# A graph network's counting sort: four counters, whole-chunk one-hots and ranks by key comparison

## The chip, the cores and the metric

One core of one Trainium2 chip. The metric is the device time of one execution in microseconds. Engines: PE (TensorE) for matmuls, DVE (VectorE), ACT (ScalarE), POOL (GpSimd, which here issues the indirect DMAs), SP (SyncE, which issues plain DMAs).

## What is computed

Four graph layers over 12,500 nodes and 412,500 edges (`src`, `dst`, sorted by `dst`), each behind a layer norm and a ReLU and added to `x`:

```python
# L0: weighted sum of the source rows, then a linear layer
ft = segment_sum(h[src] * edge_weight, dst);  x = x + ft @ W.T + b
# L1: edge features pooled by SOURCE node (sum, max, mean), then a small MLP
seg_sum = segment_sum(edge_attr, src);  seg_max = segment_max(edge_attr, src)
h1 = concat([seg_sum, where(cnt > 0, seg_max, 0), seg_sum / max(cnt, 1), u[batch]])
x = x + relu(h1 @ W1 + b1) @ W2 + b2
# L2: relation-typed messages hw[etype, src], mean by dst, mixed with the node's own row
# L3: attention over the edges of a dst node (leaky ReLU, softmax, weighted sum, elu)
```

The edges come sorted by `dst`, but L1 pools by `src`. So the kernel sorts the 32 edge features by source itself, and that sort is what the change rewrites.

## The kernel before

The padded edges lie as 128 partitions of J = 3240 columns, walked in NCH = 54 chunks of L = 60 columns. The stages run one after the other, each in its own block with its own semaphores: the layer norm and tables; the weighted sum over the first third of the chunks, whose spare time counts the edges of each source; the sort; the weighted sum over the rest, whose spare time counts the edges of each dst and pools the sorted rows; L1's MLP; the relation layer; the attention layer. In nearly all of them POOL issues one indirect DMA per column (128 rows, one of each partition).

A key (source node) is split into `low` = key & 127 and `high` = key >> 7 (HT = 98 values). A matmul of the one-hot of low (128 edges x 128) with the one-hot of high (128 x 98) adds the counts of a column's 128 keys into a 128 x 98 table in PSUM. In `gathered_layer` with `counts` (lines 383 to 400 on the DVE, 640 to 658 on PE) this gives the number of edges of each source, and from it `first_src`, the place of a source's first row. POOL's `gather` there waits (line 360) for PE to have passed its first matmul (line 644), and that waits for the DVE's zeroed tile `zero_b` (line 457).

In `scatter_by_source` each column is handled alone, in a chain over the engines that the semaphores keep in order: the DVE makes low and high (lines 791, 792); PE transposes low (880); ACT copies the transpose twice (825, 826); PE adds the column to the running table pC (859) and ACT snapshots it into `counts` (816); PE looks up each edge's count by lowT x counts (862, fp32); for edges of one column that share a key, PE finds pairs of equal low (873), the DVE masks them to lower partitions (`mask`, 751) and PE adds those with the same high to the look-up (867); the DVE picks each edge's entry (`pick`, 757). When a chunk's 60 columns are picked, `hand_on` (764) writes `place_i`. ACT copies the features of the chunk into rows with their key (831, 834), from what SP loaded (715). POOL's `issue` (719 to 730) then waits for the rows and the places of the chunk and issues 60 indirect DMAs, each of which scatters 128 rows of 33 floats to `by_src`. At its 16th DMA it waits until the chunk before has landed and gives that row and place buffer free (`rows_used`, 730). Ahead of the first chunk POOL issues 60 gathers for the next stage (`gather_lead`, 165).

Of the kernel before, what the change touches and what calls it, by code (L numbers as in the profile page):

```python
# [22 lines left out]
I32 = mybir.dt.int32  # L23
ALU = mybir.AluOpType
# [17 lines left out]
def build(nc, x, src, dst, etype, weight, attr, W0, b0, u, W1, b1, W2, b2, Wr, attn_l, attn_r, out, L):  # L42
# [11 lines left out]
    assert NCH % 6 == 0 and HT % TG == 0 and L % 2 == 0 and NP > N  # L54
# [13 lines left out]
    by_src = nc.dram_tensor("by_src", [EP + 2, A + 1], F32, kind="Internal").ap()  # L68

    ctx = ExitStack()  # L70
    with ctx:
# [41 lines left out]
        stat = sb("stat", [P, 4, HT])  # L113
        src_all = sb("src_all", [P, J + 2 * L], I32)
# [138 lines left out]
        def gathered_layer(kind, table, width, rows_out, c0, c1, index, counts=None, pooled=False, weights=None,  # L253
# [10 lines left out]
            with ExitStack() as c:  # L264
# [24 lines left out]
                if counts:  # L289
# [6 lines left out]
                    zero_b = sb(f"{NAME}_zero_b", [P, P], BF16, c)  # L296
# [83 lines left out]
                def _(dve):  # L380
# [160 lines left out]
                    if counts:  # L541
                        steps = Steps(dve, place_steps)
                        dve.wait_ge(counted, 1)
                        v.tensor_copy(count[:], C[:, 0:HT]).then_inc(count_ready, 1)
# [94 lines left out]
                if counts:  # L639
                    @block.tensor  # L640
                    def _(pe):
                        mm = nc.tensor.matmul
                        pe.wait_ge(zeroed, 1)
                        mm(C[:, 0:HT], zero_b[:], zero_b[:, 0:HT], start=True, stop=False, skip_group_check=True)
# [10 lines left out]
                        mm(C[:, 0:HT], zero_b[:], zero_b[:, 0:HT], start=False, stop=True, skip_group_check=True).then_inc(counted, 1)  # L655
# [7 lines left out]
        def scatter_by_source(lead_chunk):  # L663
# [5 lines left out]
            AHEAD = 4  # L669
            with ExitStack() as c:  # L670
# [3 lines left out]
                def sem(name):  # L674
                    return semaphore(f"sort_{name}", c)

                feat = slots("feat", [P, L, A])
                row = slots("row", [P, L, A + 1])
                place = slots("place", [P, L])
                place_i = slots("place_i", [P, L], I32)  # L680
                parts_i = sb("sort_parts_i", [P, 2, L], I32, c)
                parts = sb("sort_parts", [P, 2, L], F32, c)
                low = slots("low", [P, P], BF16, 4)
                high = slots("high", [P, HT], BF16, 6)
                lowT = slots("lowT", [P, P], BF16, 4)
                lowTf = slots("lowTf", [P, P], F32, 4)
                before = slots("before", [P, P], BF16, 4)
                counts = slots("counts", [P, HT])
                junk = slots("junk", [P, HT])
                ident_b = sb("ident_b", [P, P], BF16, c)  # L690
                pT = [ps(f"pT{s}", [P, 1024], BF16, c) for s in range(2)]
                pS = [ps(f"pS{s}", [P, 512], F32, c) for s in range(2)]
# [4 lines left out]
                (rows_ready, rows_used, split, parted, onehot, turned, turned_copied, same_low, before_ready, summed,  # L697
                 counted, copied, placed, place_ready, cleared, issuing) = (
                    sem(n) for n in ("rows_ready", "rows_used", "split", "parted", "onehot", "turned", "turned_copied",
                                     "same_low", "before_ready", "summed", "counted", "copied", "placed", "place_ready",  # L700
                                     "cleared", "issuing"))
                primed = sem("primed")
                block = phase(c)
                PIECES = 10 if L % 20 == 0 else L // 2
                PIECE, EVERY = L // PIECES, L // 2 // PIECES
                END = NCH * L

                @block.sync
                def _(sp):
                    with sp.Fori(0, NCH // 2) as i:  # L710
                        for s in range(2):
                            at = (2 * i + s) * L

                            sp.wait_ge(rows_ready, 2 * i + s + 1)
                            sp.dma_start(feat[s][:], attr.rearrange("(p j) f -> p j f", p=P)[:, bass.ds(at, L), :]).then_inc(loaded[s], 16)

                @block.gpsimd
                def _(pool):
                    def issue(k, s, n):

                        pool.wait_ge(rows_ready, k + 3)
                        pool.wait_ge(place_ready, k + 2)
# [8 lines left out]

                    for n in range(3):
# [12 lines left out]
                def _(dve):  # L745
                    v = nc.vector

                    def mask(t, q):

                        dve.wait_ge(same_low, t + AHEAD)  # L750
                        v.tensor_tensor(before[q % 4][:], pS[q % 2][:, 0:P], below_b[:], ALU.mult).then_inc(before_ready, 1)  # L751

                    def pick(t, q, s):

                        dve.wait_ge(summed, t + AHEAD)
                        dve.wait_ge(placed, t - 1 + AHEAD)
                        v.tensor_tensor_reduce(out=junk[q % 2][:], in0=pG[q % 3][:, 0:HT], in1=high[q % 6][:], scale=1.0, scalar=0.0,
                                               op0=ALU.mult, op1=ALU.add, accum_out=place[s][:, q:q + 1]).then_inc(placed, 1)

                    def hand_on(k, t, s):  # L760
# [810 lines left out]
```

## Time and profile before

| | us |
|---|---|
| median of 3 runs | 17329.31 (17328.6 to 17329.87) |
| the profiled execution | 17329.82 |
| its span, first to last instruction | 17328.1 |

| engine | busy, share of the span |
|---|---|
| POOL | 12829.9 us, 74% |
| DVE | 7653.9 us, 44% |
| ACT | 4262.8 us, 25% |
| PE | 3949.3 us, 23% |

The sort lies between 1513 us (its first gather on POOL) and about 5712 us. In the rows below a group by line reads: line, engine, operation, output<-input, shapes, count | busy us, mean ns of one | idle time just before them and what ended it. "issue" means that the engine waited for nothing that the profile shows.

### The profile page before, as it was taken

Reading aid. Unit: us, or ns where it says so; the run is one execution under the profiler, and the core shown is the slowest. Engines: PE = TensorE matmul, PEld = TensorE weight load, DVE = VectorE, ACT = ScalarE, POOL = GpSimd, SP = SyncE. Lnnn points to the kernel's source line nnn. Section 1 sums busy time; section 2 is a strip of 40 time slices with the busy share of each in tenths; the row PEclk is TensorE's granted clock in tenths of the full one; section 3 lists DMA queues with packets and bytes.
Section 4 is the critical chain, followed back from the end, with each engine's and each line's share of the span. In section 5 each row is a group of like instructions: output and inputs, shape, how many; then the busy total and the mean of one; then the engine's idle time right before and its main releaser. Section 6 shows DMA issues by size and latency. Waiting matters only on the chain. (4 is left out here: it accounts for less than half of the span.)

```text
span 17328.1 us, 124954 instructions
## 1 busy us (share of the span) xinstructions
PE 3949.3 (23%) x27624; PEld 3277.1 (19%) x27624; DVE 7653.9 (44%) x21407; ACT 4262.8 (25%) x11114; POOL 12829.9 (74%) x13464
## 2 busy tenths in 40 slices
PE   1225777777776010111410000000010000000001
PEld 1114665566565010011300000000010000000001
DVE  6777666666665677777511111111141222222223
ACT  0003444444444223222311111111110011111111
POOL 6777777777777677777667777777777777777776
PEclk9999555555555555555755555555555555555555
DMA  2211101101100233333322212221222222222222
GB/s 77 54 49 47 28 25 28 28 25 28 28 25 23 95 109 116 111 112 109 100 70 53 53 49 54 53 53 49 53 47 42 51 55 55 55 50 55 55 55 49
DMA packets 577820, 984.93 MB, mean 57 GB/s; under 512 B 308592, under 2 KB 360529, under 8 KB 541777
## 3 DMA queue, kind: packets, MB, share of 16 engines
q0 software_dynamic: 430432, 388.76, 11.9%
q10 hardware_dynamic: 34560, 436.30, 6.3%
q1 hardware_dynamic: 112368, 155.91, 3.2%
q14 instruction: 436, 3.56, 0.1%
q8 instruction: 24, 0.39, 0.0%
HBM read 458.57 MB, written 521.52 MB: 57 GB/s over the span
## 5 line engine op out<-in xcount | busy, mean ns | idle before, releaser
L363 POOL DMA_INDIRECT rel_G<-rel_table,rel_idx x3240 | 3068.0, 947 | 1083.7 <-issue 987.1
L725 POOL DMA_INDIRECT by_src<-sort_row,sort_place_i x3240 | 3138.1, 969 | 987.4 <-issue 987.4
L363 POOL DMA_INDIRECT att_G<-att_table,att_idx x3240 | 3056.9, 943 | 992.7 <-issue 992.7
L363 POOL DMA_INDIRECT lead_rows<-h_table,wsum_idx x3120 | 2960.1, 949 | 1084.7 <-issue 950.2
L862 PE MATMUL pG<-sort_counts,sort_lowTf 128*128 128x98 f32 x6484 | 2166.0, 434 | 0.0
L862 PEld LDWEIGHTS pG<-sort_counts,sort_lowTf 128*128 128x128 f32 x6484 | 1654.6, 312 | 0.0
L516 DVE SCALAR_TENSOR_TENSOR rel_Gf<-rel_Sf,rel_keep_first,rel_Gf 128x64 f32<-128x64 f32 x54 | 18.1, 334 | 3548.3 <-ACT rel_Gf L606 3548.3
L751 DVE TENSOR_TENSOR sort_before<-pS,below_b 128x128 bf16<-128x128 f32 x3242 | 943.5, 291 | 1279.2 <-PE pS L873 1156.2
L492 DVE TENSOR_TENSOR_SCAN att_near<-att_near,er_in 128x60 f32<-128x60 f32 x54 | 19.1, 354 | 3008.1 <-DMA att_G<-att_table,att_idx 3008.1
L652 PE MATMUL wsum_C<-wsum_high,wsum_low 128*128 128x98 fp8e4 x6480 | 563.7, 282 | 3431.6 <-DVE wsum_high L400 3431.6
L825 ACT COPY sort_lowT<-pT 128x128 bf16<-128x128 bf16 x3240 | 860.6, 266 | 1332.8 <-PE pT L880 1276.8
L652 PEld LDWEIGHTS wsum_C<-wsum_high,wsum_low 128*128 128x128 fp8e4 x6480 | 522.8, 142 | 3472.4 <-issue 3472.4
L859 PE MATMUL pC<-sort_high,sort_low 128*128 128x98 bf16 x3242 | 891.0, 275 | 761.3 <-ACT sort_counts L816 749.0
L606 ACT COPY rel_Gf<-rel_G 128x3840 f32<-128x3840 f32 x54 | 359.7, 6661 | 2828.4 <-DMA rel_G<-rel_table,rel_idx 2828.4
L880 PE MATMUL pT<-ident_b,sort_low 128*128 128x128 bf16 x3240 | 914.2, 282 | 275.2 <-DVE sort_high L792 250.0
L1023 PE MATMUL pR<-ident,att_tail 128*66 128x128 f32 x2 | 0.7, 436 | 4233.4 <-DVE att_fk L958 4233.4
L873 PE MATMUL pS<-sort_lowT 128*128 128x128 bf16 x3241 | 952.8, 294 | 0.0
L1023 PE MATMUL pR<-ident,rel_tail 128*64 128x128 f32 x2 | 0.7, 431 | 4111.0 <-DVE rel_fk L958 4111.0
L399 DVE TENSOR_TENSOR wsum_low<-iota_b,wsum_parts 128x3840 fp8e4<-128x3840 bf16 x216 | 896.0, 4148 | 13.1 <-DVE wsum_parts L391 13.1
L867 PE MATMUL pG<-sort_high,sort_before 128*128 128x98 bf16 x3243 | 895.1, 276 | 0.0
L826 ACT CAST sort_lowTf<-pT 128x128 f32<-128x128 bf16 x3240 | 883.2, 273 | 0.0
L792 DVE TENSOR_SCALAR sort_high<-iota_b,sort_parts 128x98 bf16<-128x98 bf16 x3240 | 878.8, 271 | 0.0
(388 smaller groups left out, 12097.8 us busy)
## 6 DMA issues: line engine op xcount, KB each, us to landing
scan_att<-att_S ACTq DMA_DIRECT2D x54, 1980.0 KB, 6.7
scan_wsum<-wsum_S ACTq DMA_DIRECT2D x54, 1920.0 KB, 6.4
scan_pool<-pool_S ACTq DMA_DIRECT2D x72, 1440.0 KB, 5.2
scan_rel<-rel_S ACTq DMA_DIRECT2D x54, 1920.0 KB, 6.5
pool_row<-by_src SPq DMA_DIRECT2D x36, 1485.0 KB
sort_feat<-in_attr SPq DMA_DIRECT2D x54, 960.0 KB
by_src<-sort_row,sort_place_i POOLq DMA_INDIRECT x3240
rel_G<-rel_table,rel_idx POOLq DMA_INDIRECT x3240
```

Source lines behind the costliest of these rows:

```text
L363: pool.indirect_dma_start(out=G[s][:, j, :], out_offset=None, in_=table, in_offset=bass.IndirectOffsetOnAxis(ap=idx[s][:, j:j + 1], axis=0 ...
L399: v.tensor_tensor(low[b][:], iota(P), part(0, P), ALU.is_equal, saturate=False)
L652: last = mm(C[:, 0:HT], low[g % NB][:, j, :], high[g % NB][:, j, :], start=False, stop=False, skip_group_check=True)
L725: pool.indirect_dma_start(out=by_src, out_offset=bass.IndirectOffsetOnAxis(ap=place_i[s][:, j:j + 1], axis=0), in_=row[s][:, j, :], in_off ...
L751: v.tensor_tensor(before[q % 4][:], pS[q % 2][:, 0:P], below_b[:], ALU.mult).then_inc(before_ready, 1)
L792: v.tensor_scalar(high[q % 6][:], iota_b[:, 0:HT], parts[:, 1, q:q + 1], None, ALU.is_equal).then_inc(onehot, 1)
L826: a.copy(lowTf[q % 4][:], pT[q % 2][:, 0:P]).then_inc(turned_copied, 1)
L859: mm(pC[:, 0:HT], low[q % 4][:], high[q % 6][:], start=False, stop=False, skip_group_check=True).then_inc(counted, 1)
L862: mm(pG[q % 3][:, 0:HT], lowTf[q % 4][:], counts[q % 2][:], start=True, stop=False, skip_group_check=True)
L867: mm(pG[q % 3][:, 0:HT], before[q % 4][:], high[q % 6][:], start=False, stop=True, skip_group_check=True).then_inc(summed, 1)
L873: mm(pS[q % 2][:, 0:P], lowT[q % 4][:], lowT[q % 4][:], start=True, stop=True).then_inc(same_low, 1)
L880: nc.tensor.transpose(pT[q % 2][:, 0:P], low[q % 4][:], ident_b[:]).then_inc(turned, 1)
```

## The change

In the sort, columns 4g to 4g + 3 of a chunk make one step (STEPS = 15 a chunk), and each belongs to its own counter: four tables of 98 columns side by side in one bank of PSUM, filled from a base that adds, for counter w, the counts of the counters before it. The one-hots `low`, `high` and `lowT` of a whole chunk are made by one DVE instruction each; lowT comes from a byte copy of all low parts, which SP broadcasts to all partitions, instead of PE's transposes. The rank of an edge among the edges of its column is the number of lower partitions with the same key: SP loads, for each partition, the keys of the 128 partitions before it (from `key_rows`, with 128 rows of -1 ahead), the DVE compares and adds. PE per step does four bf16 updates and four fp32 look-ups, ACT one snapshot of 392 columns. The row buffers lie in H, and rows are filled in four pieces. The stage before counts into four tables in turn, and at its start makes and stores the 16-bit keys and 8-bit low parts.

```diff
+            # first weighted-sum stage, SP
+                    if counts and by == "src":
+                        by_chunk = lambda a: a.rearrange("p (k j) -> p k j", k=NCH)
+                        sp.wait_ge(rows_made, 1)
+                        sp.dma_start(key_rows[:, 0:P, :].rearrange("k p j -> p k j"),
+                                     none16[:].unsqueeze(1).to_broadcast([P, NCH, L])).then_inc(rows_stored, 16)
+                        sp.dma_start(key_rows[:, P:2 * P, :].rearrange("k p j -> p k j"), by_chunk(key16)).then_inc(rows_stored, 16)
+                        sp.dma_start(low_rows.rearrange("k p j -> p k j"), by_chunk(low8)).then_inc(rows_stored, 16)
+                        sp.wait_ge(rows_stored, 48)
+            # first weighted-sum stage, DVE, ahead of the zeroed tile
+                    if counts and by == "src":
+                        v.memset(none16[:], -1)
+                        v.tensor_copy(key16, src_all[:, 0:J])
+                        v.tensor_scalar(low_i, src_all[:, 0:J], 127, None, ALU.bitwise_and).then_inc(keys_made, 1)
+                        dve.wait_ge(keys_made, 1)
+                        v.tensor_copy(low8, low_i).then_inc(rows_made, 1)
                     if counts:
                         v.memset(ones[:], 1.0)
                         v.memset(zero_b[:], 0.0).then_inc(zeroed, 1)
...
+                        if by == "src":
+                            v.tensor_reduce(count[:], C[:, 0:SW * HT].rearrange("p (w h) -> p h w", w=SW), AX, ALU.add).then_inc(count_ready, 1)
+                            v.tensor_copy(streams[:], C[:, 0:SW * HT].rearrange("p (w h) -> p w h", w=SW))
...
                                 for j in range(HL):
-                                    last = mm(C[:, 0:HT], low[g % NB][:, j, :], high[g % NB][:, j, :],
+                                    w = (g * HL + j) % SW
+                                    last = mm(C[:, w * HT:(w + 1) * HT], low[g % NB][:, j, :], high[g % NB][:, j, :],
...
+            # sort: tiles
+                low = sb("sort_low", [P, L, P], BF16, c)
+                high = sb("sort_high", [P, L, HT], BF16, c)
+                lowT = sb("sort_lowT", [P, L, P], F32, c)
+                keys = sb("sort_keys", [P, P * L], I16, c)
+                lows = sb("sort_lows", [P, P * L], U8, c)
+                parts = ps("sort_parts", [P, 512], c=c)[:, 0:3 * L].rearrange("p (m j) -> p m j", m=3)
...
+            # sort: SP, per chunk k
+                            sp.wait_ge(ranked, k + 1)
+                            sp.dma_start(keys[:].unsqueeze(1), earlier_keys[:, bass.ds(k, 1), :]).then_inc(keys_loaded, 16)
+                            sp.dma_start(lows[:].unsqueeze(1), every_low[:, bass.ds(k, 1), :]).then_inc(keys_loaded, 16)
+
+                            sp.wait_ge(rows_ready, k + 1)
+                            sp.dma_start(feat[s][:], ...).then_inc(loaded[s], 16)
...
+            # sort: DVE
+                    def one_hots(k):
+                        dve.wait_ge(ranked, k + 1)
+                        v.tensor_scalar(parts_i[:, 0, :], src_all[:, bass.ds(k * L, L)], 127, None, ALU.bitwise_and)
+                        v.tensor_scalar(parts_i[:, 1, :], src_all[:, bass.ds(k * L, L)], 7, None, ALU.logical_shift_right)
+                        v.tensor_copy(parts[:, 2, :], src_all[:, bass.ds(k * L, L)]).then_inc(split, 1)
+                        dve.wait_ge(split, k + 1)
+                        v.tensor_copy(parts[:, 0:2, :], parts_i[:]).then_inc(parted, 1)
+                        dve.wait_ge(parted, k + 1)
+                        dve.wait_ge(updated, STEPS * k + 1)
+                        part = lambda m, w: parts[:, m, :].unsqueeze(2).to_broadcast([P, L, w])
+                        iota = lambda w: iota_b[:, 0:w].unsqueeze(1).to_broadcast([P, L, w])
+                        v.tensor_tensor(low[:], iota(P), part(0, P), ALU.is_equal)
+                        v.tensor_tensor(high[:], iota(HT), part(1, HT), ALU.is_equal)
+                        dve.wait_ge(keys_loaded, 32 * k + 32)
+                        v.tensor_scalar(lowT[:], lows[:].rearrange("p (x j) -> p j x", j=L), own_part[:, 0:1], None,
+                                        ALU.is_equal).then_inc(ones_ready, 1)
+                    def rank_in_tile(k):
+                        by_row = keys[:].rearrange("p (x j) -> p x j", j=L)
+                        v.tensor_tensor(by_row, by_row, parts[:, 2, :].unsqueeze(1).to_broadcast([P, P, L]), ALU.is_equal).then_inc(matched, 1)
+                        dve.wait_ge(matched, k + 1)
+                        v.tensor_reduce(rank[:], keys[:].rearrange("p (x j) -> p j x", j=L), AX, ALU.add).then_inc(ranked, 1)
+                    def weigh(t, n):
+                        dve.wait_ge(summed, t + 3)
+                        dve.wait_ge(placed, t + 1)
+                        g = n % STEPS
+                        v.tensor_tensor(prod[n % 2][:], pG[n % 3][:, 0:W].rearrange("p (w h) -> p w h", w=WAYS),
+                                        high[:, WAYS * g:WAYS * (g + 1), :], ALU.mult).then_inc(picked, 1)
+                    def pick(t, n, s):
+                        dve.wait_ge(picked, t + 4)
+                        g = n % STEPS
+                        v.tensor_reduce(place[s][:, WAYS * g:WAYS * (g + 1)], prod[n % 2][:], AX, ALU.add).then_inc(placed, 1)
+                    def hand_on(k, s):
+                        dve.wait_ge(placed, STEPS * k + (STEPS + 2))
+                        dve.wait_ge(ranked, k + 2)
                         dve.wait_ge(rows_used, k + 2)
+                        v.tensor_tensor(place_i[s][:], place[s][:], rank[:], ALU.add).then_inc(place_ready, 1)
...
+                            one_hots(k)
+                            rank_in_tile(k)
+                            for g in range(STEPS):
+                                t, n = k * STEPS + g, s * STEPS + g
+                                weigh(t, n)
+                                if g >= 1:
+                                    pick(t - 1, n - 1, s)
+                            pick(k * STEPS + (STEPS - 1), s * STEPS + STEPS - 1, s)
+                            hand_on(k, s)
...
+            # sort: ACT
+                    def snapshot(t, n):
+                        act.wait_ge(updated, t + 1)
+                        act.wait_ge(summed, t + 1)
+                        a.copy(cnt[n % 2][:], pC[:, 0:W]).then_inc(snapped, 1)
+                    def fill_rows(k, i, s, e):
+                        if e == 0:
+                            act.wait_ge(loaded[s], 16 * i + 16)
+                            act.wait_ge(rows_used, k + 2)
+                            a.copy(row[s][:, :, A], src_all[:, bass.ds(k * L, L)])
+                        last = a.copy(row[s][:, e * PIECE:(e + 1) * PIECE, 0:A], feat[s][:, e * PIECE:(e + 1) * PIECE, :])
+                        if e == PIECES - 1:
+                            last.then_inc(rows_ready, 1)
...
+                            for g in range(STEPS):
+                                snapshot(k * STEPS + g, s * STEPS + g)
+                                if g % 3 == 2 and g // 3 < PIECES:
+                                    fill_rows(k, i, s, g // 3)
...
+            # sort: PE, per chunk: wait for ones_ready, then 15 times update and look_up
+                    def update(t, g):
+                        pe.wait_ge(snapped, t + 1)
+                        for w in range(WAYS):
+                            last = mm(pC[:, w * HT:(w + 1) * HT], low[:, WAYS * g + w, :], high[:, WAYS * g + w, :],
+                                      start=False, stop=False, skip_group_check=True)
+                        last.then_inc(updated, 1)
+                    def look_up(t, g, n):
+                        pe.wait_ge(picked, t + 1)
+                        for w in range(WAYS):
+                            last = mm(pG[n % 3][:, w * HT:(w + 1) * HT], lowT[:, WAYS * g + w, :], cnt[n % 2][:, w * HT:(w + 1) * HT],
+                                      start=True, stop=True, skip_group_check=True)
+                        last.then_inc(summed, 1)
```

## Rows read from the trace of the kernel before

**Rows 1.** Groups by line, POOL: the sort's scatter, gathers of two other stages.

```profile
L725 POOL DMA_INDIRECT by_src<-sort_row,sort_place_i x3240 | 3138.1, 969 | 987.4 <-issue 987.4
...
L363 POOL DMA_INDIRECT att_G<-att_table,att_idx x3240 | 3056.9, 943 | 992.7 <-issue 992.7
L363 POOL DMA_INDIRECT lead_rows<-h_table,wsum_idx x3120 | 2960.1, 949 | 1084.7 <-issue 950.2
```

**Rows 2.** Timeline of POOL (start us, duration us, idle before): the sort's start and middle.

```profile
1587.12 0.94 POOL L168 DMA_INDIRECT lead_rows<-h_table,src_all  x1 [0.30 <-issue]
1588.37 1.01 POOL L725 DMA_INDIRECT by_src<-sort_row,sort_place_i  x1 [0.30 <-issue]
...
4081.42 0.97 POOL L725 DMA_INDIRECT by_src<-sort_row,sort_place_i  x1 [0.31 <-issue]
4082.70 0.97 POOL L725 DMA_INDIRECT by_src<-sort_row,sort_place_i  x1 [0.30 <-issue]
```

**Rows 3.** Windows, sort: length; busy PE, PEld, DVE, ACT, POOL; PEclk, DMA share, GB/s.

```profile
4410.00:4420.00 10.00, 0.00 (x0) 0.00 (x0) 0.00 (x0) 0.00 (x0) 7.76 (x8) 0.50 0.06 14
...
5600.00:5700.00 100.00, 0.00 (x0) 0.00 (x0) 0.00 (x0) 0.00 (x0) 75.93 (x80) 0.50 0.06 13
```

**Rows 4.** ACT in the sort: a wait (total, times, longest) and the snapshot's min/median/max.

```profile
ACT sort_row L831 <- POOLq L730: 319.0, 21, 20.6
...
L816 ACT COPY sort_counts<-pC x3241: 241/261/291, 1521.0 to 5595.0; 128x98 f32<-128x98 f32 x191
```

**Rows 5.** Timeline of the DVE, first weighted sum: one-hot compares, one operand in PSUM.

```profile
1306.75 4.15 DVE L399 TENSOR_TENSOR wsum_low<-iota_b,wsum_parts 128x3840 fp8e4<-128x3840 bf16 x1
...
1310.82 3.21 DVE L400 TENSOR_TENSOR wsum_high<-iota_b,wsum_parts 128x2940 fp8e4<-128x2940 bf16 x1
1313.94 4.15 DVE L399 TENSOR_TENSOR wsum_low<-iota_b,wsum_parts 128x3840 fp8e4<-128x3840 bf16 x1
```

**Rows 6.** Groups by line, DVE: strided multiplies, and a tensor_scalar inside SBUF.

```profile
L512 DVE TENSOR_TENSOR att_Gf<-att_G,att_near 128x3840 f32<-128x3840 f32 x54 | 376.7, 6975 | 0.0
L488 DVE TENSOR_TENSOR wsum_Gf<-lead_rows,wsum_near 128x3840 f32<-128x3840 f32 x54 | 357.4, 6619 | 1.9
...
L1036 DVE TENSOR_SCALAR sel<-iota_g,att_fk 128x896 f32<-128x896 f32 x14 | 9.4, 680 | 0.0
```

**Rows 7.** PE: windows with their granted clock, weight loads by timeline and by group.

```profile
12857.00:12861.00 4.00, 3.25 (x14) 3.06 (x14) 3.83 (x8) 0.00 (x0) 3.06 (x4) 0.50 0.14 25
12857.17 3.06 PEld L1040 LDWEIGHTS pK<-rel_cin,sel 128*128 128x128 f32 x14 [8.41 <-DVE sel L1036]
...
8486.00:8490.00 4.00, 4.00 (x29) 3.15 (x27) 1.21 (x4) 0.55 (x1) 3.08 (x4) 1.00 0.15 33
8485.34 1.64 PEld L1040 LDWEIGHTS pK<-pool_cin,sel 128*128 128x128 f32 x14
...
L859 PEld LDWEIGHTS pC<-sort_high,sort_low 128*128 128x128 bf16 x3242 | 335.5, 103 | 799.3 <-ACT sort_counts L816 785.6
```

**Rows 8.** DMA: a window of the sort's feature load; POOL's queue (packets, MB, share).

```profile
4450.00:4451.00 1.00, 0.95 (x9) 0.52 (x7) 0.94 (x6) 0.88 (x6) 0.69 (x2) 1.00 1.01 425
...
q0 software_dynamic: 430432, 388.76, 11.9%
```

**Rows 9.** Timeline of DVE and POOL in the first layers: instructions that meet.

```profile
8447.20 6.69 DVE L1138 TENSOR_TENSOR X<-X,bias 128x6272 f32<-128x6272 f32 x1
8448.16 6.55 POOL L901 DMA_INDIRECT H<-scan_pool,end_src  x1 [0.30 <-issue]
...
8529.33 1.15 POOL L901 DMA_INDIRECT V_wsum<-scan_wsum,end_dst  x1 [0.30 <-issue]
8529.58 0.68 DVE L1036 TENSOR_SCALAR sel<-iota_g,pool_fk 128x896 f32<-128x896 f32 x1
```

**Rows 10.** Timeline of the first weighted sum's start: the zeroed tile, POOL's first gather.

```profile
81.67 0.11 DVE L457 MEMSET wsum_zero_b<- 128x64 uint32 x1
...
82.82 1.14 POOL L363 DMA_INDIRECT lead_rows<-h_table,wsum_idx  x1 [80.77 <-PEq L646]
```

More of the change, by code:

```diff
@@ L23 @@
 I32 = mybir.dt.int32
+I16 = mybir.dt.int16
+U8 = mybir.dt.uint8
 ALU = mybir.AluOpType
@@ L675, in sem @@
                     return semaphore(f"sort_{name}", c)
+                free = H[:].rearrange("p h d -> p (h d)")
+                RW = L * (A + 1)
+                row = [free[:, s * RW:(s + 1) * RW].rearrange("p (j f) -> p j f", f=A + 1) for s in range(2)]
                 feat = slots("feat", [P, L, A])
-                row = slots("row", [P, L, A + 1])
+                cnt = slots("cnt", [P, W])
+                prod = slots("prod", [P, WAYS, HT])
                 place = slots("place", [P, L])
                 place_i = slots("place_i", [P, L], I32)
+                rank = sb("sort_rank", [P, L], F32, c)
+                base = sb("sort_base", [P, WAYS, HT], F32, c)
+                own_part = sb("sort_own_part", [P, 1], F32, c)
                 parts_i = sb("sort_parts_i", [P, 2, L], I32, c)
[L682 to L692, printed above, removed]
+                low = sb("sort_low", [P, L, P], BF16, c)
[4 more added lines that the diff above has]
+                parts = ps("sort_parts", [P, 512], c=c)[:, 0:3 * L].rearrange("p (m j) -> p m j", m=3)
                 pG = [ps(f"pG{s}", [P, 512], F32, c) for s in range(3)]
@@ L730, in issue @@
                                 pool.sem_inc(rows_used, 1)
+                    nc.gpsimd.iota(own_part[:], [[0, 1]], base=0, channel_multiplier=1,
+                                   allow_small_or_imprecise_dtypes=True).then_inc(based, 1)
                     for n in range(3):
@@ L746, in _ @@
                     v = nc.vector
[L748 to L758, printed above, removed]
@@ L760, in hand_on @@
-                    def hand_on(k, t, s):
-                        dve.wait_ge(placed, t + 1 + AHEAD)
-                        dve.wait_ge(rows_used, k + 2)
-                        v.tensor_copy(place_i[s][:], place[s][:]).then_inc(place_ready, 1)
-                    for tile in (*low, *high, *lowT, *lowTf, *before, *place):
-                        v.memset(tile[:], 0.0)
-                    for b in range(2):
-                        v.tensor_copy(counts[b][:], first_src[:])
-                    v.tensor_copy(ident_b[:], ident[:]).then_inc(cleared, 1)
@@ L774, in _ @@
+                    v.tensor_copy(base[:, 0, :], first_src[:]).then_inc(based, 1)
+                    for w in range(1, WAYS):
+                        dve.wait_ge(based, w + 1)
+                        v.tensor_tensor(base[:, w, :], base[:, w - 1, :], streams[:, w - 1, :], ALU.add).then_inc(based, 1)
+                    dve.wait_ge(based, WAYS + 1)
+                    dve.sem_inc(ranked, 1)
+                    for n in range(2):
                         dve.sem_inc(placed, 1)
-                    for n in range(2):
-                        dve.sem_inc(parted, 1)
+                    for n in range(3):
+                        dve.sem_inc(picked, 1)
@@ L841, in _ @@
                     mm = nc.tensor.matmul
-                    pe.wait_ge(cleared, 1)
-                    mm(pC[:, 0:HT], ident[:], first_src[:], start=True, stop=False, skip_group_check=True)
-                    for b in range(2):
-                        mm(pS[b][:, 0:P], low[0][:], low[0][:], start=True, stop=True)
-                    for b in range(3):
-                        last = mm(pG[b][:, 0:HT], low[0][:], high[0][:], start=True, stop=True, skip_group_check=True)
-                    last.then_inc(primed, 1)
@@ L850, in _ @@
-                    pe.wait_ge(primed, 1)
-                    for n in range(AHEAD):
-                        pe.sem_inc(same_low, 1)
-                        pe.sem_inc(summed, 1)
-                        pe.sem_inc(counted, 1)
-                    def count(t, q):
-                        pe.wait_ge(copied, t + AHEAD)
-                        mm(pC[:, 0:HT], low[q % 4][:], high[q % 6][:], start=False, stop=False,
-                           skip_group_check=True).then_inc(counted, 1)
-                        pe.wait_ge(placed, t + AHEAD)
-                        mm(pG[q % 3][:, 0:HT], lowTf[q % 4][:], counts[q % 2][:], start=True, stop=False, skip_group_check=True)
@@ L864, in add_before @@
-                    def add_before(t, q):
-                        pe.wait_ge(before_ready, t + AHEAD)
-                        mm(pG[q % 3][:, 0:HT], before[q % 4][:], high[q % 6][:], start=False, stop=True,
-                           skip_group_check=True).then_inc(summed, 1)
-                    def pairs(t, q):
-                        pe.wait_ge(turned_copied, t + AHEAD)
-                        mm(pS[q % 2][:, 0:P], lowT[q % 4][:], lowT[q % 4][:], start=True, stop=True).then_inc(same_low, 1)
+                    pe.wait_ge(based, WAYS + 1)
@@ new lines, in _ @@
+                    for n in range(2):
+                        pe.sem_inc(summed, 1)
+                    mm(pC[:, 0:W], ident[:], base[:].rearrange("p w h -> p (w h)"), start=True, stop=False,
+                       skip_group_check=True).then_inc(updated, 1)
+                    def update(t, g):
[4 more added lines that the diff above has]
+                        last.then_inc(updated, 1)
```

117 lines of the change are left out of this document (37 added, 80 removed).

## The prediction

> **What bounds the kernel now.** I read the groups by line of GpSimd (POOL) first. The scatter of the sort is 3240 indirect DMAs of 969 ns, each with 0.30 us of idle "issue" ahead of it, and the gathers of the other stages look alike: 943 and 949 ns and the same idle time [rows 1]. An engine that is idle only for its own issue waits for nobody. The timeline of POOL then shows the interval, 1.25 us after the last gather that leads the sort and 1.27 to 1.28 us between scatters, and no break where the one passes into the other [rows 2]. By the group it is (3138.1 + 987.4) / 3240 = 1.273 us. A chunk of 60 columns therefore takes 60 x 1.273 = 76.4 us, and 54 chunks 4125 us.
>
> Third, the windows: between 4410 and 4420 us PE, DVE and ACT are all at 0.00 while POOL goes on, and in the whole last 100 us of the scatter as well [rows 3]. So the counting, the thing the change rewrites, runs ahead of POOL, is held back each chunk (ACT's wait for POOL before it fills a row buffer, 319 us over 21 chunks [rows 4]) and is finished long before the end. Work saved there, per column four instructions of the DVE, three of ACT and five of PE, is worth nothing. The change can only move the time through what it does to POOL, or by making the counting slower than 76.4 us a chunk.
>
> **The change part by part.** The DVE's new chunk first, by prices of its kind.
> - Splitting the keys: four small instructions and two hand-overs, about 1.0 us.
> - low and high: one-hot compares with one operand in PSUM, as in the first stage, where 3840 elements start 4.07 us and 2940 elements 3.12 us ahead of the next instruction [rows 5]. Twice those sizes: 8.1 + 6.2 us.
> - lowT: 7680 bytes read at a step of 60 bytes, fp32 out, one source and both sides in SBUF. The nearest rows for the step are the two multiplies that read 3840 elements at steps of 256 and 260 bytes, 6619 and 6975 ns [rows 6]: without 0.16 us of fixed cost 1.68 and 1.78 ns an element, against 1.06 for the contiguous compare [rows 5]. At one element a time lowT takes 13.1 to 13.8 us, say 13.4. But a tensor_scalar with both sides in SBUF runs at two elements a time: 896 elements in 680 ns [rows 6], where one at a time would be 0.93 us without any fixed cost. Half of 7680 at the strided rate is 6.6 to 7.0 us, say 6.8; the bounds are 4.2 us (two at a time, the step free) and 13.4 us (one at a time).
> - Ranks: the compare in place, 8.1 + 0.2 us, and the reduction at a step of 120 bytes, one element a time like every reduction: 13.4 us (8.2 if the step is free).
> - The steps: PE may run three look-ups ahead of the DVE, so while the ranks are made it does three and then waits. The other 12 follow. An fp32 matmul is two weight loads and two passes; 14 loads in a row take 3.06 us at a granted clock of 0.50, which is 1.2 GHz [rows 7], so 0.437 us a matmul and 1.75 us for four. Four bf16 updates at 103 ns a load [rows 7] add 0.42. Twelve look-ups and eleven updates: 25.6 us. The DVE's own two instructions of 392 elements a step (about 0.5 us each) and ACT's snapshot (98 columns take 261 ns [rows 4], 392 some 0.55 us) lie beside it. 0.7 us to start again, 1.8 us for the last weigh, pick and place, 0.3 us for the loop.
>
> Sum of a chunk: 1.0 + 8.1 + 6.2 + 6.8 + 8.3 + 13.4 + 0.7 + 25.6 + 1.8 + 0.3 = 72.2 us, and 78.8 us with lowT at 13.4. low, high and lowT have one buffer each, so nothing of the next chunk overlaps this chain. The DVE's place hand-over still waits for POOL's 16th scatter of the chunk before; ACT's row fill in step 2 waits for the same and holds the snapshots. From there to the hand-over are 12 steps, 20.4 + 26 + 3 = 49 us into that chunk's scatter, so this wait leaves POOL over 25 us of slack.
>
> The key loads: 1.97 + 0.98 MB a chunk on SP's queue, issued when the ranks of the chunk before are done and needed 43 us later; the engines reach 425 GB/s on the loads of the rows' features, queued behind them [rows 8], so about 7 us, hidden. At the stage's start the base sums and POOL's iota (under 2 us) and the first chunk, ready some 75 us in, lie beside the 60 leading gathers, 60 x 1.25 = 75 us and lowT's hold; at worst (lowT 13.4, port free) POOL waits 6 us once.
>
> **What it does to POOL.** Here the trace has a warning. A 6.69 us DVE instruction with two SBUF inputs (start 8447.20) makes the one POOL DMA that starts inside it last 6.55 us. The 0.68 us tensor_scalar that runs two at a time does it too: the POOL DMA that meets it lasts 1.15 us instead of 0.94 [rows 9]. The ends tell when: 0.82 us after the DVE's end (8454.71 against 8453.89) where the DVE was first, 0.22 us after it (8530.48 against 8530.26) where POOL was 0.25 us ahead. So POOL needs the DVE's port twice in each DMA, about 0.13 and 0.73 us after its start, and stands still until the whole DVE instruction is over. Compares with one operand in PSUM do not do this: the weighted-sum stages are full of them, and their gathers last 949 ns against 943 [rows 1]. Of the new instructions all long ones have one SBUF input and a PSUM input, or are reductions, except lowT. If lowT runs two at a time, POOL loses its 6.8 us less the 0.3 us that pass on average before POOL's next need: 6.5 us a chunk. All 54 lie in POOL's chain, the first in the leading gathers: 54 x 6.5 = 351 us. POOL's chunk is then 82.9 us and the counting's 72.2 us is hidden.
>
> Whether lowT with a byte input runs two at a time is not in the rows, which have 4-byte inputs. I take it that it does: operation, scalar operand and output type are those of the 680 ns row. [...]
>
> On the step, the Trainium skill (Vector Engine (DVE) Microarchitecture Reference, 5.2 Measured stream behaviour on trn2) measured 2.50 ns an element at a step of 24 words, which is dearer than the 1.68 and 1.78 ns of this trace's steps. By it lowT would be an estimated 9.8 us and the time 17,849 us.
>
> **The first stage.** POOL's first gather waits for PE, which waits for the zeroed tile: 81.67 to 82.82 us [rows 10]. Four new instructions and one hand-over stand ahead of it, three of them with 3240 elements. At two a time 1.8 us each, 5.8 us in all; at one a time 3.5 each, 10.9. I take 5.8: all are one-source with both sides in SBUF. It is the only other thing on POOL's path. The 20,736 small pieces written by SP, at the 77 ns a packet of POOL's queue (0.119 x 16 x 17,328 us / 430,432 [rows 8]), keep 16 engines 99 us; the first gathered chunk may then land near 195 us, and is needed by about 230, when POOL has issued the second. With that cover gone each microsecond counts once. Four counters in one bank and the longer reduction at the stage's end cost nothing: POOL gathers 60 rows meanwhile.
>
> Sum: 17,329.8 (profiled execution; span 17,328.1, and 1.7 around it; the median of the runs is 17,329.3) + 5.8 + 351 = 17,687 us. With 4.2 us for lowT 17,546; at 13.4 us of held port 18,043.
>
> **Rivals.**
> - The port stays free and the chain decides (lowT one at a time, 13.4 us): 78.8 us a chunk against 76.4, 54 x 2.4 = 130, so 17,465 us. For it: byte inputs have no row. Against: the row of a one-source instruction with both sides in SBUF runs two at a time [rows 6].
> - No slower: the port stays free and the chain stays under 76.4 us, because steps of 60 and 120 bytes are cheaper than those of the rows (8.2 for both lowT and the reduction: 68.4 us), or because PE gets its full clock in the 26 us burst. There 14 loads take 1.64 us [rows 7], so four look-ups 0.94 and the chain falls by over 10 us. Then 17,336 us. It decides from 76.4 us down; for it speaks that the clock was 1.00 in a dense fp32 stretch, against it that 14 loads by themselves, after idle time, ran at 0.50 [rows 7].
> - Faster: the scatter's 1.273 us would fall to the gather's 1.248 if the sort's many small two-at-a-time DVE instructions cost POOL those 25 ns: 3240 x 0.025 = 81 us, 17,255 us. Against: POOL does 8 scatters, no more, in the 10 us in which the DVE is idle [rows 3].
>
> **How the numbers follow.** Forecast 0.64, chain decides 0.16, no change 0.17, faster 0.03. The measurement tells about 0.2%, 35 us. So faster 0.03, same 0.17, slower 0.80. The forecast's own range is 17,540 to 17,850. The range goes down to 17,333 to take in the unchanged case and up to 17,800; left out are the faster case, a lowT over 8.9 us and a chain over 85 us, together about 0.12.
>
> **What would show it.** Right: one POOL DMA of 6 to 7 us in each chunk, beside a lowT of the same length, all others 0.97; PE, DVE and ACT idle together in each chunk; lowT and the reduction near 6.8 and 13.4 us. Wrong: all POOL DMAs at 0.97 and no gaps (no change), or POOL waiting between chunks for the places (the chain). Most at risk are lowT's mode and the price of its step.

## The result and the profile after

The changed kernel takes 17,665.03 us (median of 8 runs, 17,660.83 to 17,667.96) against 17,328.96 for the kernel before on the same chip: ratio 1.0193, 95% interval 1.0182 to 1.0204. The forecast was 17,687. The profiled execution took 17,664.66 us (span 17,662.9), 334.8 more than the one of before.

Groups by line of POOL, answering to [rows 1]: line, engine, operation, names, count | busy us, mean ns | idle before. The third row is the 120 gathers that lead a stage, 60 of them ahead of the sort's scatter; the fourth is the same group in the kernel before.

```profile
L764 POOL DMA_INDIRECT by_src<-H,sort_place_i x3240 | 3465.9, 1070 | 987.4 <-issue 987.4
L385 POOL DMA_INDIRECT lead_rows<-h_table,wsum_idx x3120 | 2956.4, 948 | 1090.3 <-issue 950.2 <-PEq L678 86.3 <-PE wsum_C L685 53.7
L174 POOL DMA_INDIRECT lead_rows<-h_table,src_all x120 | 119.4, 995 | 37.0 <-issue 37.0
...
L168 POOL DMA_INDIRECT lead_rows<-h_table,src_all x120 | 113.3, 945 | 43.9 <-issue 43.9
```

POOL still waits for nobody in the sort: its idle time there is 987.4 us, all "issue", as before. Yet its scatters are busy for 3465.9 instead of 3138.1 us, and its leading gathers for 119.4 instead of 113.3: 333.9 us together. That is the whole loss, but for 5.6 us at the first stage's start and about -4.7 us of small differences elsewhere, -3.7 of them in the gathers of the second row (2956.4 against 2960.1). The timeline around one lowT shows where they lie, answering to [rows 2, 9]:

```profile
4369.65 0.97 POOL L764 DMA_INDIRECT by_src<-H,sort_place_i  x1 [0.30 <-issue]
4370.93 0.96 POOL L764 DMA_INDIRECT by_src<-H,sort_place_i  x1 [0.30 <-issue]
4372.20 6.95 POOL L764 DMA_INDIRECT by_src<-H,sort_place_i  x1 [0.30 <-issue]
4372.23 6.80 DVE L805 TENSOR_SCALAR sort_lowT<-sort_lows,sort_own_part 128x7680 f32<-128x7680 uint8 x1
4379.45 0.97 POOL L764 DMA_INDIRECT by_src<-H,sort_place_i  x1 [0.30 <-issue]
...
4454.80 6.76 DVE L805 TENSOR_SCALAR sort_lowT<-sort_lows,sort_own_part 128x7680 f32<-128x7680 uint8 x1
```

The DMA that starts 0.03 us ahead of lowT ends 0.12 us after it. There are 54 such POOL DMAs in the trace, one beside each lowT, 6.86 to 7.55 us long, and the next lowT comes 82.57 us later: POOL's chunk of 76.4 us and 6.2 more.

The DVE's groups by line, for the terms of the chunk:

```profile
L801 DVE TENSOR_TENSOR sort_low<-iota_b,sort_parts 128x7680 bf16<-128x7680 bf16 x54 | 440.3, 8154 | 7.1
L802 DVE TENSOR_TENSOR sort_high<-iota_b,sort_parts 128x5880 bf16<-128x5880 bf16 x54 | 338.7, 6272 | 0.0
L805 DVE TENSOR_SCALAR sort_lowT<-sort_lows,sort_own_part 128x7680 f32<-128x7680 uint8 x54 | 367.0, 6796 | 0.0
L811 DVE TENSOR_TENSOR sort_keys<-sort_keys,sort_parts 128x7680 int16<-128x7680 int16 x54 | 440.6, 8160 | 0.0
L813 DVE TENSOR_REDUCE sort_rank<-sort_keys 128x60 f32<-128x7680 int16 x54 | 785.6, 14549 | 1.9
```

Windows of one chunk and of the sort's end (columns as in [rows 3, 7]), and ACT's wait for POOL over the whole trace, first in the kernel before, then in the changed one:

```profile
4402.00:4420.00 18.00, 0.00 (x0) 0.00 (x0) 2.12 (x5) 0.00 (x0) 13.61 (x15) 0.50 0.62 232
4420.00:4426.00 6.00, 4.79 (x29) 4.77 (x30) 1.37 (x3) 2.60 (x7) 4.60 (x5) 0.50 0.07 14
4426.00:4440.00 14.00, 11.10 (x116) 10.93 (x115) 12.05 (x27) 5.82 (x12) 10.65 (x12) 0.99 0.06 13
5940.00:6040.00 100.00, 0.00 (x0) 0.00 (x0) 0.00 (x0) 0.00 (x0) 75.93 (x80) 0.50 0.06 13
...
ACT sort_row L831 <- POOLq L730: 760.1, 51, 24.1
...
ACT H L876 <- POOLq L769: 1943.7, 52, 38.6
```

From 4402 to 4420 us PE and ACT have nothing to do until POOL's 16th scatter gives a row buffer free; the key loads run there (DMA share 0.62). The 319.0 us over 21 chunks of [rows 4] are the part of the wait of before that lies after 4000 us; the whole is 760.1 us. The counting is now held back 1944 us, 37 us a chunk instead of 15: it got quicker, and POOL slower.

The first stage's start, answering to [rows 10]:

```profile
81.54 1.81 DVE L479 CAST H<-src_all 128x3240 int16<-128x3240 int32 x1
83.27 1.84 DVE L480 TENSOR_SCALAR H<-src_all 128x3240 int32<-128x3240 int32 x1
85.14 1.85 DVE L482 CAST H<-H 128x3240 uint8<-128x3240 int32 x1
86.97 0.17 DVE L484 MEMSET wsum_ones<- 128x128 f32 x1
87.12 0.22 DVE L485 MEMSET wsum_zero_b<- 128x196 uint32 x1
...
88.38 1.14 POOL L385 DMA_INDIRECT lead_rows<-h_table,wsum_idx  x1 [86.33 <-PEq L678]
```

### The profile page after: what moved, and what is told of

Its sections match the earlier page's. It is cut to its first block and busy times, and to the rows that moved or that the text cites. A ratio compares the mean times of both kernels' runs of the same rounds, so it can differ in the third digit from the quotient of the medians.

```text
span 17662.9 us, 69901 instructions
## 1 busy us (share of the span) xinstructions
PE 2110.0 (12%) x17889; PEld 1962.2 (11%) x17889; DVE 8242.2 (47%) x7122; ACT 2755.0 (16%) x1879; POOL 13160.6 (75%) x13465
## 5 line engine op out<-in xcount | busy, mean ns | idle before, releaser
L764 POOL DMA_INDIRECT by_src<-H,sort_place_i x3240 | 3465.9, 1070 | 987.4 <-issue 987.4
L385 POOL DMA_INDIRECT lead_rows<-h_table,wsum_idx x3120 | 2956.4, 948 | 1090.3 <-issue 950.2
L911 PE MATMUL pG<-sort_cnt,sort_lowT 128*128 128x98 f32 x6480 | 1135.5, 332 | 32.9 <-DVE sort_prod L820 32.9
L911 PEld LDWEIGHTS pG<-sort_cnt,sort_lowT 128*128 128x128 f32 x6480 | 1028.0, 241 | 33.3 <-DVE sort_prod L820 33.3
L820 DVE TENSOR_TENSOR sort_prod<-pG,sort_high 128x392 f32<-128x392 f32 x810 | 453.3, 565 | 1137.1 <-PE pG L911 1080.4
L421 DVE TENSOR_TENSOR wsum_low<-iota_b,wsum_parts 128x3840 fp8e4<-128x3840 bf16 x216 | 896.0, 4148 | 13.1 <-DVE wsum_parts L413 13.1
L813 DVE TENSOR_REDUCE sort_rank<-sort_keys 128x60 f32<-128x7680 int16 x54 | 785.6, 14549 | 1.9
L903 PE MATMUL pC<-sort_high,sort_low 128*128 128x98 bf16 x3240 | 336.3, 237 | 3164.7 <-ACT sort_cnt L869 1849.3
L869 ACT COPY sort_cnt<-pC 128x392 f32<-128x392 f32 x810 | 392.6, 485 | 1978.8 <-PE pC L903 1933.7
L422 DVE TENSOR_TENSOR wsum_high<-iota_b,wsum_parts 128x2940 fp8e4<-128x2940 bf16 x216 | 692.9, 3208 | 0.0
L624 ACT COPY pool_S<-H 128x2880 f32<-128x2880 f32 x72 | 364.2, 5058 | 1266.2 <-DVE H L449 1076.8
L644 ACT COPY att_S<-att_Sf 128x3840 f32<-128x3840 f32 x54 | 399.1, 7390 | 913.9 <-DVE att_Sf L550 913.9
```

Source lines behind the costliest of these rows:

```text
L385: pool.indirect_dma_start(out=G[s][:, j, :], out_offset=None, in_=table, in_offset=bass.IndirectOffsetOnAxis(ap=idx[s][:, j:j + 1], axis=0 ...
L421: v.tensor_tensor(low[b][:], iota(P), part(0, P), ALU.is_equal, saturate=False)
L422: v.tensor_tensor(high[b][:], iota(HT), part(1, HT), ALU.is_equal, saturate=False).then_inc(oh_ready, 1)
L624: nc.scalar.copy(pS[:].rearrange("p j f -> p f j"), pSf[:, :, rows]).then_inc(ptaken, 1)
L644: nc.scalar.copy(S[s][:, :, 0:D].rearrange("p j f -> p f j"), Sf[:]).then_inc(taken_out, 1)
L764: pool.indirect_dma_start(out=by_src, out_offset=bass.IndirectOffsetOnAxis(ap=place_i[s][:, j:j + 1], axis=0), in_=row[s][:, j, :], in_off ...
```

## The experiments

What had to be told apart: is POOL stopped because lowT holds the port, or is the time lost by the DVE's long chain, or by something else that the change brings? The kernel before took 17,325.15 us beside the first four runs and 17,325.55 beside the last four.

**lowT's constant in PSUM.** The operation and the bytes are the same; only the constant comes from PSUM, and lowT becomes an instruction with two sources.

```diff
-                        v.tensor_scalar(lowT[:], lows[:].rearrange("p (x j) -> p j x", j=L), own_part[:, 0:1], None,
-                                        ALU.is_equal).then_inc(ones_ready, 1)
+                        v.tensor_tensor(lowT[:], lows[:].rearrange("p (x j) -> p j x", j=L),
+                                        own_ps.unsqueeze(1).to_broadcast([P, L, P]), ALU.is_equal).then_inc(ones_ready, 1)
...
+                    v.tensor_copy(own_ps, own_part[:]).then_inc(based, 1)
+                    dve.wait_ge(based, WAYS + 2)
...
```

> lowT is made from the same bytes, but compares them with a copy of own_part that lies in PSUM, so it is no longer an instruction with one source and both sides in SBUF. Theory (the port): lowT runs one element at a time, 13 to 14.5 us instead of 6.80, and POOL no longer stands still beside it: every scatter 0.97 us, none above 2 us. The chain of a chunk by the durations of the changed kernel is 1.0 + 8.2 + 6.3 + 14 + 8.4 + 14.5 + 0.7 + 19 + 2.1 = 74 us, just under POOL's 76.4, so about 17,335 us, the longer instruction giving the faster kernel. Rival (the DVE's time or the chain of a chunk is what was lost): 7 us more of it a chunk makes it slower still, about 18,040 us. Rival (every long DVE instruction on these tiles stops POOL): 13.5 us lost a chunk, about 18,060 us.

17,326.7 us, 1.0002 of before (0.9992 to 1.0011). Groups by line, sort:

```profile
L766 POOL DMA_INDIRECT by_src<-H,sort_place_i x3240 | 3137.4, 968 | 987.3 <-issue 984.0 <-DMA by_src<-H,sort_place_i 3.4
L807 DVE TENSOR_TENSOR sort_lowT<-sort_lows,sort_parts 128x7680 f32<-128x7680 uint8 x54 | 707.6, 13105 | 0.0
```

lowT lasts nearly twice as long, and the whole loss of the sort is gone: the DVE's time is not what counted. Both rivals fall.

**The same with a longer chain.** The one-hot low is made twice in each chunk, which holds no port.

```diff
-                        v.tensor_tensor(low[:], iota(P), part(0, P), ALU.is_equal)
+                        v.tensor_tensor(low[:], iota(P), part(0, P), ALU.is_equal).then_inc(made_once, 1)
+                        dve.wait_ge(made_once, k + 1)
+                        v.tensor_tensor(low[:], iota(P), part(0, P), ALU.is_equal)
...
```

> As the version with lowT's constant in PSUM, and the one-hot low is made twice, which adds 8.2 us to the chain of each chunk and holds no port. Theory: the chain of a chunk is then 74 + 8.3 = 82 us, more than POOL's 76.4, so POOL waits for the places in each chunk: about 17,335 + 54 x 6 = 17,660 us, all scatters still 0.97 us. If the chain is shorter than 68 us, nothing changes, 17,335 us; each microsecond that the result lies off 17,660 tells 1/54 us of the chain's length.

17,441.77 us (1.0068, 1.0051 to 1.0085), 115 us above the run before it and not 330. POOL's waits name a new one, and the DVE's timeline gives the chain: from one compare to the next 78.67 us.

```profile
POOL by_src L767 <- DVE sort_place_i L839: 115.8, 50, 2.6
...
4295.91 8.14 DVE L816 TENSOR_TENSOR sort_keys<-sort_keys,sort_parts 128x7680 int16<-128x7680 int16 x1
4304.09 14.55 DVE L818 TENSOR_REDUCE sort_rank<-sort_keys 128x60 f32<-128x7680 int16 x1
...
4337.59 0.22 DVE L839 TENSOR_TENSOR sort_place_i<-sort_place,sort_rank 128x60 int32<-128x60 f32 x1 [0.19 <-DVE sort_place L832]
...
4374.58 8.13 DVE L816 TENSOR_TENSOR sort_keys<-sort_keys,sort_parts 128x7680 int16<-128x7680 int16 x1
```

So the expectation was 3.6 us too long a chunk. The second low starts 8.18 us after the first (4347.28 against 4339.10); without it the chain is 70.5 us with lowT at 13.1, and 64.2 with lowT at 6.8. The chain does become the bound where it passes 76.4 us, but neither the change nor its version with the slow lowT reaches that.

**lowT in pieces.** One edit with 15, 4 and 2 pieces; that with 15:

```diff
+                        CUT = L // 15
+                        for e in range(15):
+                            at_e = slice(e * CUT, (e + 1) * CUT)
+                            last = v.tensor_scalar(lowT[:, at_e, :], lows[:].rearrange("p (x j) -> p j x", j=L)[:, at_e, :],
+                                                   own_part[:, 0:1], None, ALU.is_equal)
+                        last.then_inc(ones_ready, 1)
```

> lowT is made in 15 instructions of 4 columns (512 elements) each, same operation and operands, about 0.5 us each. Theory (POOL waits for the DVE instruction that runs, and passes when it ends): POOL gets its turn between the pieces, up to 15 times; each of some 5 DMAs that meet them waits twice for a quarter of a microsecond, so 2 to 3 us a chunk, about 17,450 us, with many scatters of 1.1 to 1.8 us and none of 6 us. Rival (the DVE keeps the port while it has work): nothing changes, 17,665 us, with one scatter of 7 us or more in each chunk.

> lowT is made in 4 instructions of 15 columns (1920 elements), about 1.75 us each. Theory (POOL needs the port twice in each DMA and waits each time for the instruction that runs): one need is met at the end of each piece, and the next comes 0.6 us later, so about 1.15 us are lost in each piece, 4.4 to 4.8 us a chunk, about 17,580 us, and the scatters that meet the pieces last 2.5 to 4 us. Rival (the DVE keeps the port while it has work): 17,665 us. Rival (POOL needs the port once in a DMA): one DMA passes at each gap, 4 times 0.6 us lost, about 17,470 us.

> The changed kernel with lowT in two instructions of 30 columns, about 3.45 us each, which is the length of each of the four pieces of 15 columns that cost nothing. Theory (an even number of columns goes two elements at a time and stops POOL, an odd number doesn't): POOL is let through once between the two, a DMA of 3 to 4 us beside each, 2.8 + 2.85 us lost a chunk, so about 17,630 us (17,600 to 17,665). Rival (an instruction as short as 3.45 us doesn't stop POOL, whatever the number of columns): 17,326 us.

Measured: 15 pieces 17,437.09 us (1.0064, 1.0047 to 1.0081), 4 pieces 17,325.89 (1.0001, 0.9991 to 1.001), 2 pieces 17,642.79 (1.0184, 1.0169 to 1.02). lowT by tile, in that order (min/median/max of one instruction in ns):

```profile
L808 DVE TENSOR_SCALAR sort_lowT<-sort_lows,sort_own_part x810: 621/644/748, 1536.1 to 5646.0; 128x512 f32<-128x512 uint8 x162
```

```profile
L808 DVE TENSOR_SCALAR sort_lowT<-sort_lows,sort_own_part x216: 3432/3442/3452, 1536.1 to 5539.4; 128x1920 f32<-128x1920 uint8 x108
```

```profile
L808 DVE TENSOR_SCALAR sort_lowT<-sort_lows,sort_own_part x108: 3483/3523/3623, 1536.3 to 5842.1; 128x3840 f32<-128x3840 uint8 x108
```

The 4 pieces missed their expectation and are the best evidence: 1920 elements take 3442 ns, 1.79 each, while 3840 elements in the 2 pieces take 3523, 0.92 each. A piece of 15 columns goes one element at a time and costs POOL nothing; one of 30 columns is as long, goes two at a time, and two of them cost 5.9 us a chunk ((17,642.8 - 17,326.7) / 54). The Trainium skill (VectorE: DVE Perf Modes, What auto-detection actually checks) asks for outermost dimensions that are both even or equal; here the source's is 15 and the destination is one run of 1920 elements, and the trace agrees with it: 15 columns, the one odd number measured, fall out of the mode, 4, 30 and 60 do not.

The timelines show how POOL gets through: first 15 pieces, then three chunks of the run with 2.

```profile
4303.99 8.63 DVE L808 TENSOR_SCALAR sort_lowT<-sort_lows,sort_own_part 128x512 f32<-128x512 uint8 x15
4304.74 1.38 POOL L764 DMA_INDIRECT by_src<-H,sort_place_i  x1 [0.30 <-issue]
4306.43 1.40 POOL L764 DMA_INDIRECT by_src<-H,sort_place_i  x1 [0.30 <-issue]
```

```profile
4356.60 3.65 POOL L764 DMA_INDIRECT by_src<-H,sort_place_i  x1 [0.30 <-issue]
4356.62 6.94 DVE L808 TENSOR_SCALAR sort_lowT<-sort_lows,sort_own_part 128x3840 f32<-128x3840 uint8 x2
4360.56 3.86 POOL L764 DMA_INDIRECT by_src<-H,sort_place_i  x1 [0.30 <-issue]
...
1974.03 6.96 DVE L808 TENSOR_SCALAR sort_lowT<-sort_lows,sort_own_part 128x3840 f32<-128x3840 uint8 x2
1974.45 6.66 POOL L764 DMA_INDIRECT by_src<-H,sort_place_i  x1 [0.30 <-issue]
...
4274.61 6.96 DVE L808 TENSOR_SCALAR sort_lowT<-sort_lows,sort_own_part 128x3840 f32<-128x3840 uint8 x2
4275.03 7.40 POOL L764 DMA_INDIRECT by_src<-H,sort_place_i  x1 [0.31 <-issue]
```

With 15 pieces POOL passes where a piece ends: in most chunks five DMAs take about 1.39 us instead of 0.97, and the longest of all 260 takes 1.75; 2.0 us a chunk are lost ((17,437.1 - 17,326.7) / 54).

With 2 pieces it does not always pass. In 11 of the 54 chunks it gets through between the pieces, and each piece holds a DMA of its own (the first chunk above). In 43 one DMA of 6.4 to 7.7 us meets both, and its end tells what happened. In 25 of these the first need fell into the first piece and the DMA ended 0.12 us after the second, as in the chunk at 1974 us: the first need was met between the pieces, and the second waited for the second piece. In the other 18 nothing was met between them, as in the chunk at 4274 us, where the DMA also began 0.42 us after the first piece but ended 0.85 us after the second. So the DVE can keep the port from one instruction to the next, and loses it at other times; what decides this no run here shows.

**The kernel before, with a hold added.** At column 30 of each chunk's counting the DVE makes a piece of lowT's compare that nobody reads, of 30 columns (below) or of 15.

```diff
+                                if q == L // 2:
+                                    v.tensor_scalar(extra_out[:, 0:30, :], extra_in[:].rearrange("p (x j) -> p j x", j=L)[:, 0:30, :],
+                                                    below_b[:, 0:1], None, ALU.is_equal)
...
```

> The kernel before, with one extra DVE instruction a chunk (at column 30 of the sort's counting) that nobody waits for: 30 columns of lowT's compare of bytes, from a tile of zeros into a tile that nobody reads. 30 is an even number of columns; by the two lengths measured so far for pieces of 4 and of 15 columns it takes two elements at a time, about 3.45 us. Theory (such an instruction stops POOL while it lasts, whatever else the sort does): one scatter of 3.5 to 4.2 us in each chunk, 2.8 to 3.2 us lost 54 times, so 17,475 to 17,500 us. Rival (the loss needs the rest of the change, its chain or its key loads): 17,325 us.

> As the run before it, with 15 columns instead of 30: half the elements, an odd number of columns, one element at a time, so nearly the same length, 3.44 us. Theory (the shared port, not the DVE's time): no change, 17,325 us, all scatters 0.97 us. Rival (the DVE's time is what counts): the same loss as with 30 columns.

30 columns: 17,489.59 us (1.0097, 1.0081 to 1.0112), 3.0 us a chunk. 15 columns: 17,328.07 (1.0002, 0.9993 to 1.0011). By tile the extra instruction lasts, first with 30, then with 15 columns:

```profile
L798 DVE TENSOR_SCALAR sort_extra_out<-sort_extra_in,below_b x54: 3515/3536/3560, 1551.9 to 5709.3; 128x3840 f32<-128x3840 uint8 x54
```

```profile
L798 DVE TENSOR_SCALAR sort_extra_out<-sort_extra_in,below_b x54: 3441/3446/3461, 1552.2 to 5551.6; 128x1920 f32<-128x1920 uint8 x54
```

Two instructions of nearly the same length, engine, operation and place; one costs 164 us and one nothing. The loss needs nothing else of the change.

**A version with both losses treated.** lowT's constant in PSUM, and in the first stage the four key instructions behind `zero_b`:

```diff
-                    if counts and by == "src":
-                        v.memset(none16[:], -1)
...
                         v.memset(zero_b[:], 0.0).then_inc(zeroed, 1)
+                        if by == "src":
+                            v.memset(none16[:], -1)
...
```

> The version with lowT's constant in PSUM, and in the first weighted sum the key and byte copies come behind the zeroed tile instead of ahead of it. Theory: POOL's first gather starts near 82.8 us again instead of 88.4, and everything behind it 5.6 us earlier: about 17,321 us, no POOL DMA above 2 us, 0.03% under the kernel before, which is less than can be told from no change by the time alone; the start of the first gather tells it. Rival (the stores of the keys, now 5.6 us later, or the DVE's work of that stage are late for POOL's third chunk of gathers): 17,326 us or more.

17,323.87 us against 17,325.55: 0.9999 (0.999 to 1.0008), no difference that can be told. The timeline shows that the step won only half of what was expected:

```profile
82.00 1.78 DVE L482 CAST H<-src_all 128x3240 int16<-128x3240 int32 x1
83.04 2.61 POOL L385 DMA_INDIRECT lead_rows<-h_table,wsum_idx  x1 [81.00 <-PEq L678]
85.57 1.85 DVE L485 CAST H<-H 128x3240 uint8<-128x3240 int32 x1
85.96 2.28 POOL L385 DMA_INDIRECT lead_rows<-h_table,wsum_idx  x1 [0.31 <-issue]
88.54 0.94 POOL L385 DMA_INDIRECT lead_rows<-h_table,wsum_idx  x1 [0.30 <-issue]
```

The first gather starts at 83.04 us, as hoped, but the moved copies are one-source instructions inside SBUF too, and POOL's first two gathers, 1.14 and 0.95 us long in the trace of after, now take 2.61 and 2.28. The third starts at 88.54; in the trace of after it starts near 91.1 (the second starts at 89.82, and 1.25 follow). The expectation had not applied the theory to the step itself.

## Why the prediction was right, and where its terms were off

- **POOL bounds, the counting is hidden.** Right: POOL's idle time is all "issue", and the counting, quicker than before, is worth nothing; saved work shows as ACT's wait, 37 us a chunk instead of 15.
- **lowT's mode and length.** Right: a byte input goes two at a time. 6.8 us was forecast and 6.796 measured, so the step of 60 bytes costs what the 256 and 260 bytes of [rows 6] cost: 13.1 us at one a time, 1.71 ns an element. The 9.8 us worked out from the Trainium skill (Vector Engine (DVE) Microarchitecture Reference, 5.2 Measured stream behaviour on trn2) did not come: its 2.50 ns at 24 words was measured with both sources, or the destination, stepping, and here one source steps, by 15 words.
- **Loss a hit.** Forecast 6.5 us, measured 333.9 / 54 = 6.18, which is 17 of the 22 us by which the forecast lay too high. The step that was off: "less the 0.3 us that pass on average before POOL's next need". About 0.6 us passed. In the 54 pairs of the timeline (lowT's length less what its POOL DMA lasts above 0.965 us) it is 0.20 to 0.93, never near nothing: a need of POOL that comes within some 0.2 us of lowT's start is still met, and the forecast had counted the hold from the start. So the hold is about a quarter of a microsecond shorter than the instruction, close to the fixed part that lowT's lengths show for two at a time: 3270 ns more for the 3840 elements more from 3523 to 6794, so 0.25 us for no element. That the fixed part is the reason is argued, not shown.
- **Two needs in each DMA.** The ends came as the rows had them: the DMA ended 0.11 to 0.13 us after lowT where it began first or less than 0.1 us after it, and 0.83 to 0.90 where it began later (0.22 and 0.82 in [rows 9]). The pieces bear it out: with 15, a DMA's interval is 1.69 us, about three pieces of 0.57; with 2, 25 chunks have a DMA that waited once in each piece.
- **The first stage's 5.8 us.** 5.56 measured (88.38 - 82.82).
- **The chain, 72.2 us.** Measured 64.2, with two terms off in opposite directions and both hidden. The reduction took 14.5 us, not 13.4: 1.89 ns an element at a step of 120 bytes. The steps on PE with restart and tail took 19.2 us (in the run with the longer chain, from the reduction's end at 4318.6 to the places at 4337.8), not 0.7 + 25.6 + 1.8 = 28.1. The prediction took 1.2 GHz throughout; in the changed kernel, behind 35.7 us of idle PE, the window from 4420 us shows 0.50 (1.2 GHz), and the next one, with PE busy 11.1 of 14 us, 0.99: PE got 2.4 GHz within the burst, and then the DVE's two instructions of 0.565 and 0.551 us set the pace, 1.14 us a step.
- **The rivals.** "The chain decides" was priced at 78.8 us with a slow lowT; the run with the constant in PSUM made just that lowT, 13.1 us, and POOL still did not wait for the counting. Its price rested on the slow clock. "No slower" had PE's full clock and a chain well under 76.4 us right, but the port was not free. "Faster" falls too: in the last 100 us of the scatter, all other engines idle, the interval stays 1.27 us, so the scatter's 25 ns over the gathers are its own.

## What to carry to other kernels

Where GpSimd issues indirect DMAs without a pause, what an instruction of the DVE costs is not its length but whether it goes two elements at a time inside SBUF, or reads two operands there, as the 6.69 us addition of [rows 9] does, which goes one at a time (1.07 ns an element) and still stopped a DMA. In lowT, 6.8 us of the fast form cost 6.2 us a chunk, 13.1 us of the slow form cost nothing. So give such an instruction a PSUM operand, or shapes that fall out of the mode, and check that the DVE's chain still fits under POOL's; moving the instruction elsewhere beside POOL only moves the loss. And before a stage is rewritten, read which engine is idle only for its own issue there: here no quicker counting could win anything.

## What was unexpected of the hardware

- The same tensor_scalar goes one or two elements at a time by its number of columns: 15 columns 1.79 ns an element, 30 columns 0.92, 4 columns 1.26 with the fixed part of a short instruction.
- The runs show that POOL stands still, and beside which instructions; that a port is shared is the account of the Trainium skill (SBUF — State Buffer, SBUF: two separate sides). It tells of a lock that the DVE holds for a whole instruction, during which GpSimd cannot write the descriptors of its DMAs. The 15 pieces agree, with POOL passing at the ends of pieces 0.57 us apart; the 2 pieces agree in 36 of 54 chunks, and in 18 the stop went on over both instructions.
